# A fused chain of attention and MLP layers on eight cores: a step list for each engine

## What was changed

- The one list of steps becomes five lists, one for each engine, each in its own order. The order of fills, splits and loads is laid out anew.
- The context unit kv.0 is not split: its K and V are plain fp32 matmuls on the stage buffer and on the raw context.
- `out` and `down` are steps of one half of the tokens each. The last two sums (4 and 5) have their halves in two banks, the second in the third fill bank, so that add, stats, rstd and z of a half wait for that half alone.
- The value bias is stored in 16 scratch copies in HBM; each broadcast reads from all of them (16 x 8 partitions).
- The first warm matmuls work on a memset tile rather than on the identity that a DMA brings; counts go from 10 and 3 at the start to 13, 7 and 2, and from 23 and 9 at the last norm to 12 and 5.
- Epsilon is folded into `bn_aggr` (three more statistics columns), which takes out one VectorE instruction per half and norm. The masks and the key bias are prepared by GpSimd. x and the context come in a layout contiguous per partition, the context in a buffer of its own.

```diff
-def layer_steps():
-    s = norm_steps(0) + [("set_up",)] + [(kind, SELF, p) for p in range(KD) for kind in ("K0", "Q0")] + [("mask",), ("bias_keys",)]
...
-            for st in STEPS:
+            for st in STEPS["PE"]:
                 step(st)
...
+ORDER = {
+"SP": """
+    x masks.1 load.self.k small.0 load.self.q load.self.vo bv_raw load.kv.0 c load.kv.1 bv_store rows.0 small.1 load.cross.kv bv_rel.0 load.kv.2
...
+"PE": """
+    warm.13 turn.0 warm.7 Q0.1.0 K0.1.0 K0.1.1 Q0.1.1 S0.1.0 warm.2 S0.1.1 K.0 V0.1 V.0 T0.1.0 S0.1.2 O0.1.0 K.1 T0.1.1 S0.1.3 O0.1.1 T0.1.2 V.1
+    ctx0.1.0 O0.1.2 T0.1.3 O0.1.3 K0.2.0 K0.2.1 V.2 ctx0.1.1 out0.1 K.2 K.3 turn.1 V.3 Q0.2.0 V0.2 S0.2.0 Q0.2.1 K.4 S0.2.1 V.4 K.5 T0.2.0 S0.2.2
...
+    Q.7 PV.5 out.4.1 S.7 T.6 K.12 out.4.0 PV.6 out.5.0 T.7 out.5.1 out.6.1 PV.7 out.6.0 V.12 out.7.0 out.7.1 K.13 V.13 turn.4 K.14 Q.8 Q.9 S.8 V.15
...
+    S.13 Q.14 out.11.0 PV.12 out.11.1 S.14 T.13 Q.15 PV.13 out.12.1 S.15 T.14 out.12.0 out.13.0 PV.14 out.13.1 T.15 PV.15 out.14.0 out.14.1 out.15.0
+    out.15.1 warm.12 turn.5 warm.5 up.1.0 up.1.1 up.1.2 down.1.0.1 up.1.3 down.1.0.0 down.1.1.0 down.1.2.0 down.1.1.1 down.1.2.1 down.1.3.0 down.1.3.1
...
+"DVE": """
...
+    z.4 V.13 turn.4 lo.kv.15 S.8 bias.4 N.8 V.14 S.9 V.15 N.9 S.10 PV.8 N.10 PV.9 S.11 N.11 PV.10 S.12 N.12 PV.11 S.13 N.13 PV.12 S.14 N.14 S.15 PV.13
+    N.15 PV.14 PV.15 add.4.0 add.4.1 z.5.0 z.5.1 turn.5 bias.5 up.1.0 up.1.1 up.1.2 up.1.3 add.5.0 add.5.1
...
+PLAIN = {("kv", 0)}
+APART = 4
...
+        def acc_half(a, t):
+            return fill_bank[FILL_BANKS - 1][:, 0:D] if a >= APART and t == 1 else acc[:, t * D:(t + 1) * D]
...
+            def plain(out, weights, moving):
+                for j in range(KD):
+                    last = pe.matmul(out, weights(j), moving(j), start=(j == 0), stop=(j == KD - 1))
+                return last
...
-                    if st == named("warm")[0]:
-                        pe.wait_ge(small_loaded, DMA)
-                    for _ in range(key[1]):
-                        pe.transpose(PT[:, 0:P], const("ident"), const("ident"))
+                    if st == STEPS["PE"][0]:
+                        pe.wait_ge(set_up.sem, set_up.after("warm"))
+                    for _ in range(key[0]):
+                        pe.matmul(PT[:, 0:P], warm[:, :], warm[:, :], start=True, stop=True)
...
-                def add_eps(t):
-                    dve.wait_ge(mv_done.sem, mv_done.after(st + (t,)))
-                    dve.tensor_scalar(rstd[:, t:t + 1], mv[:, t, 1:2], EPS, None, ALU.add).then_inc(eps_done.sem, 1)
...
-                    dve.wait_ge(acc_full.sem, acc_full.after(st))
...
                     def add(t):
+                        dve.wait_ge(acc_full.sem, acc_full.after((a, t) if a >= APART else (a,)))
...
-                    for t in range(NT):
-                        last = three_halves(pe, acc[:, t * D:(t + 1) * D], lambda h, i: gT[h][:, 2 * f + i, t * P:(t + 1) * P],
+                    three_halves(pe, acc_half(a, t), lambda h, i: gT[h][:, 2 * f + i, t * P:(t + 1) * P],
...
+                    sp.dma_start(dram["bv_scratch"].rearrange("c (h n) -> h c n", n=HD1), bv_raw[:, 0, :].unsqueeze(1).to_broadcast([LAYERS * NH, COPIES, HD1]))\
...
+                                 dram["bv_scratch"][:, chunk * n:(chunk + 1) * n].unsqueeze(1).to_broadcast([COPIES, P // COPIES, n]))\
```

More of the change, by code:

```diff
@@ L78 @@
 EARLY_SMALL = SMALL["ln1_s"][0]
-ROW_PARTS = ((0, 2), (2, 4), (4, 8))
+ROW_PARTS = ((0, 1), (1, 4), (4, 8))
 ROWS = ("bv01", "bo01", "bv02", "bo02", "b02", "bo11", "bo12", "b12")
 BIASES = ("bo01", "bo02", "b02", "bo11", "bo12", "b12")
[L85 to L96, removed]
@@ L179 @@
[L179 to L199, removed]
@@ L213 @@
[L213 to L218, removed]
+ORDER = {
+"SP": """
+    x masks.1 load.self.k small.0 load.self.q load.self.vo bv_raw load.kv.0 c load.kv.1 bv_store rows.0 small.1 load.cross.kv bv_rel.0 load.kv.2
+    rows.1 bv_rel.1 load.kv.3 masks.2 load.kv.5 load.kv.4 bv_rel.2 load.cross.qo bv_rel.4 load.kv.6 load.kv.7 bv_rel.5 load.kv.8 bv_rel.3 load.w2.0.0
+    load.w1.0.0 load.w1.0.1 rows.2 load.w2.0.1 load.kv.9 load.qo.0 load.kv.10 load.qo.1 load.kv.11 load.qo.2 load.qo.5 load.qo.3 bv_rel.6 load.kv.12
+    load.qo.4 load.qo.6 load.qo.7 load.kv.13 load.kv.14 load.qo.8 load.qo.9 load.kv.15 load.qo.10 bv_rel.7 load.qo.12 load.qo.11 load.qo.13
+    load.w1.1.0 load.w2.1.1 load.qo.15 load.qo.14 load.w1.1.1 load.w2.1.0 y.0 y.1
@@ new lines, in named_step, with named @@
+def named_step(token):
+    return tuple(int(part) if part.isdigit() else part for part in token.split("."))
+STEPS = {engine: [named_step(token) for token in text.split()] for engine, text in ORDER.items()}
+def named(engine, *kinds):
+    return [st for st in STEPS[engine] if st[0] in kinds]
+UNITS = [st[1:] for st in named("SP", "load")]
+LO_BY_DVE = {st[1:] for st in named("DVE", "lo")}
+WIDTHS = {u: UNIT // 2 if u in (("self", "k"), ("self", "q")) else UNIT for u in UNITS}
+USES = {("self", "k"): [("K0", SELF, 0), ("K0", SELF, 1)], ("self", "q"): [("Q0", SELF, 0), ("Q0", SELF, 1)], ("self", "vo"): [("V0", SELF), ("out0", SELF)],
+        ("cross", "kv"): [("K0", CROSS, 0), ("K0", CROSS, 1), ("V0", CROSS)], ("cross", "qo"): [("Q0", CROSS, 0), ("Q0", CROSS, 1), ("out0", CROSS)]}
@@ new lines @@
+USES.update({("kv", g): [("K", g), ("V", g)] for g in range(LAYERS * PAIRS)})
+USES.update({("qo", g): [("Q", g), ("out", g, 0), ("out", g, 1)] for g in range(LAYERS * PAIRS)})
+USES.update({("w1", m, u): [("up", m, 2 * u), ("up", m, 2 * u + 1)] for m in range(2) for u in range(2)})
+USES.update({("w2", m, u): [("down", m, 2 * u + i, t) for i in range(2) for t in range(NT)] for m in range(2) for u in range(2)})
+LAST_USE = {u: max(uses, key=STEPS["PE"].index) for u, uses in USES.items()}
+PLAIN = {("kv", 0)}
@@ new lines, with accumulated @@
+CONTEXT_USES = [st for u in (("cross", "kv"), *(("kv", g) for g in range(LAYERS * PAIRS))) if u not in PLAIN for st in USES[u]]
+APART = 4
+FIRST_APART = ("out", PAIRS, 1)
+def accumulated(st):
+    if st[0] == "out0":
+        return st[1] - 1
+    return 3 + st[1] // PAIRS if st[0] == "out" else (2, 5)[st[1]]
+SUMS = {a: [st for st in STEPS["PE"] if st[0] in ("out0", "out", "down") and accumulated(st) == a] for a in range(len(BIASES))}
+ENDS = {}
+for _a, _sums in SUMS.items():
+    if _a < APART:
+        ENDS[_sums[-1]] = (_a,)
+    else:
+        ENDS.update({[st for st in _sums if st[-1] == t][-1]: (_a, t) for t in range(NT)})
@@ new lines, with fill_banks @@
+FILLS = [f for st in STEPS["PE"] for f in ([st + (p,) for p in range(KD)] if st[0] == "turn" else
+                                           [st] if st[0] in ("K0", "Q0", "V0", "ctx0", "K", "V", "Q", "up") else [])]
+SCORES = named("PE", "S0", "S")
+def fill_banks():
+    banks, before, latest = {}, {}, {}
+    for f in FILLS:
+        apart = f in named("PE", f[0]) and STEPS["PE"].index(f) > STEPS["PE"].index(FIRST_APART) or f[:2] == ("turn", 5)
+        n = FILL_BANKS - 1 if apart else FILL_BANKS
+        banks[f] = min(range(n), key=lambda bank: FILLS.index(latest[bank]) if bank in latest else -1)
+        before[f] = latest.get(banks[f])
+        latest[banks[f]] = f
+    return banks, before, latest[FILL_BANKS - 1]
@@ L230, in after, with halves @@
         return self.place[key]
-def named(*kinds):
-    return [st for st in STEPS if st[0] in kinds]
+def halves(st):
+    return st[2:] or range(NT)
 def each(steps, n):
@@ new lines, in build @@
+        acc_full = signal("acc_full", [ENDS[st] for st in STEPS["PE"] if st in ENDS])
+        x_added = signal("x_added", [(st[1], t) for st in named("DVE", "add") for t in halves(st)])
+        norms = [("stats", n) for n in range(len(BIASES))]
+        stats_done, mv_done, rstd_done = (signal(n, each(norms, NT)) for n in ("stats_done", "mv_done", "rstd_done"))
+        z_done, bias_done = signal("z_done", [(st[1], t) for st in named("DVE", "z") for t in halves(st)]), signal("bias_done", named("DVE", "bias"))
@@ L337, in build @@
         first_bias_done = sem("first_bias_done")
-        h_hi, h_lo = (signal(n, each(named("turn"), KD)) for n in ("h_hi", "h_lo"))
-        h_done = signal("h_done", [st + (p,) for st in named("turn") for p in reversed(range(KD))])
+        h_hi, h_lo = signal("h_hi", each(named("ACT", "turn"), KD)), signal("h_lo", each(named("DVE", "turn"), KD))
+        h_done = signal("h_done", [st + (p,) for st in named("DVE", "turn") for p in reversed(range(KD))])
         full = signal("fill_full", FILLS)
-        act_took = signal("act_took", [f for f in FILLS if f[0] in ("K", "Q", "Q0")])
@@ L352, in build @@
-        C_full = signal("C_full", named("PV"))
-        gelu_done, g_hi, g_lo = (signal(n, each(named("up"), 2)) for n in ("gelu_done", "g_hi", "g_lo"))
-        acc_full, x_added = signal("acc_full", named("add")), signal("x_added", each(named("add"), NT))
```

(167 more changed lines are left out.)

360 lines of the change are left out of this document (138 added, 222 removed), and 7 rows, old and new, of tables (SPLITS_BEFORE, WIDE).

## The program it belongs to

```python
def reference(x, ctx, mask_self, mask_cross, L0, L1):     # x, ctx: (32, 64, 256)
    # L0: three residual blocks, 16 heads of 16
    x = x + attention(LN(x) @ w_qkv + b_qkv, mask_self) @ w_ao + b_ao
    x = x + attention(LN(x) @ w_q + b_q, ctx @ w_kv + b_kv, mask_cross) @ w_co + b_co
    x = x + gelu_tanh(LN(x) @ w1 + b1) @ w2 + b2                     # 256 -> 1024 -> 256
    # L1: two wide cross-attentions, 16 heads of 128, each with one extra key
    for i in (1, 2):
        k = concat(ctx @ wk_i + bk_i, bias_k_i); v = concat(ctx @ wv_i + bv_i, bias_v_i)
        x = x + softmax(heads(LN(x) @ wq_i + bq_i) @ k.T / sqrt(128)) @ v @ wo_i + bo_i
    return x + gelu(LN(x) @ w_fc1 + b_fc1) @ w_fc2 + b_fc2
# scores * mask - 10000 * (1 - mask) ahead of each softmax of L0
```

## The kernel as it stood

| | value |
|---|---|
| median of 3 runs | 218.72 us |
| the profiled execution's own time | 218.39 us |
| its span (slowest core, of 212.5 to 216.4) | 216.4 us |
| PE (TensorE) busy | 196.7 us, 91% |
| DVE (VectorE), ACT (ScalarE), POOL (GpSimd) busy | 143.2, 135.3, 104.3 us |
| DMA | 27.65 MB, 128 GB/s on the mean, queue q1 42.4% of 16 engines |

### Profiler output for the unedited kernel

One profiled execution on the slowest core, in us unless ns is written; L12 is line 12 of the kernel. 1 busy time (PEld: TensorE's weight loads), 2 busy tenths in 40 slices (PEclk: granted clock), 3 DMA queues, 4 the chain that ended last, 5 costly groups with the idle time before them and its releaser, 6 DMA issues.

```text
span 216.4 us, 4324 instructions; the slowest of 8 cores (212.5 to 216.4 us)
## 1 busy us (share of the span) xinstructions
PE 196.7 (91%) x1677; PEld 184.1 (85%) x1677; DVE 143.2 (66%) x327; ACT 135.3 (63%) x271; POOL 104.3 (48%) x62
## 2 busy tenths in 40 slices
PE   1597979899979989999999999999999999988994
PEld 1586969888969879998899999997989999877993
DVE  2568974876988778997566556529377656546781
ACT  2356787045676648945778787696547977750830
POOL 2356669921340764599017462478920458316400
PEclk9999996999999999999999999999999999999999
DMA  4993999990202652667403335314673050000001
GB/s 91 227 269 63 244 351 227 215 364 14 97 22 78 183 216 61 222 197 263 126 3 142 105 114 180 92 33 170 196 192 100 3 185 14 0 0 3 2 0 48
DMA packets 9444, 27.65 MB, mean 128 GB/s; under 512 B 1040, under 2 KB 2256, under 8 KB 9424
## 3 DMA queue, kind: packets, MB, share of 16 engines
q1 hardware_dynamic: 9424, 27.38, 42.4%
HBM read 27.09 MB, written 0.28 MB: 127 GB/s over the span
## 4 chain that ended last, share of the span: by engine, by line
PE 64%; DVE 11%; POOL 8%; ACT 8%; DMA 3%; issue 3%; SPq 1%; DVEq 0%; ACTq 0%
PE fill L254 32%; PE acc L254 13%; PE C L1005 7%; POOL ring_lo L494 6%; PE S L984 4%; DMA stage<-in_w_units 3%; PE S L912 3%; ACT ring_hi L539 2%; PE PT L922 2%; PE PT L994 2%; DVE z L677 1%; POOL rstd L504 1%; PE C L934 1%; DVE stats L641 1%; DVE acc L809 1%
## 5 line engine op out<-in xcount | busy, mean ns | idle before, releaser
L494 POOL TENSOR_TENSOR ring_lo<-stage,ring_hi 128x1024 fp32r<-128x1024 f32 x38 | 92.1, 2436 | 88.7 <-ACT ring_hi L539 88.7
L539 ACT ACTIVATE ring_hi<-stage 128x1024 fp32r<-128x1024 f32 (+1 forms) x45 | 45.9, 1042 | 7.4 <-DMA stage<-in_w_units 7.3
L254 PE MATMUL fill<-hT_hi,ring_hi 128*128 128x256 f32 x108 | 33.3, 311 | 3.3 <-ACT hT_hi L552 2.7
L254 PE MATMUL fill<-hT_hi,ring_lo 128*128 128x256 f32 x108 | 31.2, 292 | 0.0
L254 PE MATMUL fill<-hT_lo,ring_hi 128*128 128x256 f32 x108 | 29.8, 294 | 0.0
L790 DVE SCALAR_TENSOR_TENSOR ctxT_lo<-C,small_sb,ctxT_hi 128x256 fp32r<-128x256 f32 x32 | 14.0, 480 | 19.0 <-ACT ctxT_hi L613 19.0
L254 PEld LDWEIGHTS fill<-hT_hi,ring_hi 128*128 128x128 f32 x108 | 21.5, 199 | 5.4 <-issue 2.6
L592 ACT ACTIVATE kT_early<-fill,bk_rel 128x256 f32<-128x256 f32 x28 | 11.8, 472 | 19.7 <-PE fill L254 19.7
L254 PEld LDWEIGHTS fill<-hT_hi,ring_lo 128*128 128x128 f32 x108 | 21.7, 201 | 0.0
L254 PE MATMUL fill<-ring_hi,c_hi 128*128 128x256 f32 x68 | 21.1, 310 | 0.5 <-DVE k L703 0.5
L254 PE MATMUL fill<-c_hi,ring_hi 128*128 128x256 f32 x68 | 20.1, 296 | 1.2 <-issue 0.9
(11 more groups left out here) (106 smaller groups left out, 478.8 us busy)
## 6 DMA issues: line engine op xcount, KB each, us to landing
stage<-in_w_units SPq DMA_DIRECT2D x43, 512.0 KB, 4.0
bv_rel<-bv_scratch SPq DMA_DIRECT2D x8, 256.0 KB, 7.2
stage<-in_w_units SPq DMA_DIRECT2D x2, 256.0 KB, 6.8
rows_sb<-in_rows SPq DMA_DIRECT2D x2, 256.0 KB, 10.1
rows_sb<-in_rows SPq DMA_DIRECT2D x1, 512.0 KB, 11.9
x_sb<-in_x SPq DMA_DIRECT2D x1, 256.0 KB, 3.5
heads<-in_cT SPq DMA_DIRECT2D x1, 256.0 KB, 7.9
out<-x_sb SPq DMA_DIRECT2D x2, 128.0 KB, 1.8
```

The costliest lines, as they stand in the source:

```text
L254: done = pe.matmul(out, weights(a, part), moving(b, part), start=(first and n == 0), stop=(last and n == len(products) - 1))
L494: pool.tensor_tensor(lo[:, 0:n_w], raw(key[0])[:, 0:n_w], hi[:, 0:n_w].bitcast(F32), ALU.subtract).then_inc(unit_lo[False].sem, 1)
L539: act.activation(unit(u)[0][:, 0:n_w], raw(u)[:, 0:n_w], ACT.Copy).then_inc(unit_hi.sem, 1)
```

## Expected

TensorE was taken to bound the dense stages, so only start, norms and end could shrink. Terms of -2.0, -0.5, -0.7, -1.2, +0.6 and -1.5 summed to -5.3 us, giving 213.4 us, range 207 to 219.

## Measured

The kernel now needs 2.9% less time.

The changed kernel takes 211.94 us (median of 4 runs, 211.76 to 212.96) against 218.55 us: ratio 0.971, 95% interval 0.966 to 0.976. The profiled execution took 211.76 us. Its slowest core spans 209.6 us instead of 216.4; the eight cores span 207.1 to 209.6.

A forecast was written before the change was run, and what follows sets the result against it.

The forecast's parts named there:

- the start: Start of the kernel: warm matmuls no longer wait for a DMA, -2 us; fewer transfers ahead of first use, -0.5 us.
- warm matmuls: First projections: TensorE at work from about 2 us on, so most of their slow-rate loss comes back, -2 us.
- load order: First loads: fewer transfers ahead of what is used first may give another -0.5 us.
- The unsplit unit: Context unit kv.0: its fp32 matmuls cost TensorE +0.6 us; GpSimd is freed of one 2.4 us subtraction.
- The order of fills: Before 100 us: the new order of fills should close some of the gaps, -1.5 us.
- Epsilon: Six layer norms: the epsilon step, 0.15 us twice per norm plus waits, leaves the chain, about -0.7 us in all.
- Two banks: Last norm, end, partly first store: first half's add and statistics run under the last sums' matmuls, -1.2 us.
- the rival: Dense stages: TensorE waits for low halves or ring slots, two or three 2.4 us subtractions exposed, 222 us; slower: chance 0.14.

## Looking back

### Why the prediction held, and which of its steps missed

The main cause is the order of the five queues in the first 90 us, built around one context unit (kv.0) that is used unsplit and so needs no low half. With the old order in all five queues, and everything else of the change in place, the kernel took 218.24 us, no faster than before within its interval; with the new order it takes 211.94. The unsplit unit is as needed: with the new order but this unit split, the kernel took 218.79 us. Half of what the order brings (3.3 of 6.8 us of median span) lies before the first residual add, and 2.0 more between the first and the third.

*"213.4 us, 207 to 219."* 211.94 us lies inside the range. The mechanism was right in part (PE's dense stages stay, waits at the start, the norms and the end shrink), but two terms of the sum were mis-sized, one too large (the start, 2.5 us against 0 to 1.4) and one too small (the order, 1.5 us against 5.4), so that its nearness to the result owes something to luck.

*The start, -2.5 us: warm matmuls -2, load order -0.5.* This step failed as a net gain. The faster projections are there (24 matmuls in 3.15 us at the full clock; 4.66 us on a core of the kernel with no warm matmuls at the start, which as a whole was some 1.6 us slower). But the new order moves the constants behind the first weights and puts more warm matmuls ahead of the projections. On the median core the first scores start at 14.4 us instead of 14.5; over four kernels with the same lists up to there it is 13.1 to 14.4, a gain of 0 to 1.4 us. The warm matmuls do little more than hold the line there. The load order was put at 0.5 us; with the old places of the constants, masks, rows and broadcasts the kernel took 214.87 us, 2.9 more. Most likely because a bias row landed later, at 31.5 us on the slowest core, and held up GpSimd's queue; weight units landed up to 3.6 us later as well.

*The unsplit unit, +0.6 us of PE time.* The price was right and beside the point: the 8 records of its K (4 fp32 matmuls) take 1.73 us in the chain, so K and V 3.5 us, where 3.4 was expected. The relief of GpSimd by one subtraction is not there in the sum (38 subtractions in both kernels, as VectorE took one fewer). What the step missed is that PE can run the unit while GpSimd still makes the low halves of the others. With it split in its place the kernel took 218.79 us, and with it split and moved later 216.38.

*The order of fills, -1.5 us before 100 us.* The direction was right and the size too small by more than 3 us: up to the third residual add the whole change gained 5.2 us, and the new lists against the old ones, all else as changed, 5.4, the load order's part included. The step counted idle PE time alone. It left out the granted clock. Between 14 and 42 us the kernel before had a granted clock of 0.92 to 0.94 on six of its cores (0.88 and 0.98 on the others), the changed one 0.99 to 1.00 on seven; 0.06 of 28 us is 1.7 us, an estimate from these rows. The mean granted clocks of all cores over all executions that the ratios use say about the same: 0.989 before, 0.989 with the old lists and 0.996 in the changed kernel, with mean spans of 215.0, 214.1 and 207.7 us; so, as far as the clock is on record, at most 1.5 of the 6.4 us that the lists bring is clock, an estimate. With kv.0 split the mean is 0.976 of 214.9 us: at most 4.2 of the 7.2 us lost. So a wait of PE can be paid twice, in itself and in slower matmuls behind it. The Trainium skill, "TensorE: Matmul & The Clock Gate", section "Part 1: The HAM clock gate (the "warmup" mystery)", tells of these two levels, 1.2 GHz for an idle and 2.4 GHz for a busy array; the trace agrees, with 12 matmuls in 1.43 us at one level and starts 0.21 us apart, instead of 0.12, at the other.

*Epsilon, -0.7 us.* Not settled, and in the old order too large. All changes but the new order, taken together, leave the stages to the third and fourth residual adds as they were within 0.02 us, though both contain a norm, and the stage to the second 0.3 us shorter. In the new order the way from the first add to z is 0.2 us shorter at norm 1, where nothing but this step changed on it. Over the six norms that makes some part of 1 us only where nothing else hides it; the step was not put back alone.

*Two banks, -1.2 us.* Right in the new order: with one bank for each of the last sums the last stage is 1.1 to 1.2 us longer. With the old order kept, all the other changes together, the two banks among them, shorten that stage by only 0.6 us.

*"Slower, if subtractions of 2.4 us are exposed, 222 us."* It did not come about, but something like it did when the unit was split again: 5.8 us of waiting behind GpSimd, though at the start and not in the dense stages that the rival named. The rival had the right mechanism, and that the lists avoid it is a large part of the gain. The Trainium skill, "PSUM — Partial Sum Buffer", section "Engine vs sequencer instructions", says that the queues of ScalarE, VectorE and GpSimd are strictly first in, first out, and that matmuls start in program order. The trace with the unit split agrees: the weights of self-attention's values were ready at 19.3 us, and their matmuls stood for another 3.8 us behind those of the unit's K, which waited until 23.1.

What stays open: how the 3.3 us before the first add divide between waits and clock, whether an order made for a split unit could do as well, and what the 16 copies bring. The broadcast of a bias chunk lands after 6.8 us instead of 9.1 in the first 60 us, but no run had one copy in the new order.

### What to carry to other kernels

Where every engine walks one list, a wait for a transfer can stand ahead of work that doesn't need it (with the old order a unit's rounding held up the exponential, and PE waited up to 3.2 us); give each engine a list of its own, and check in each queue what stands directly ahead of the instruction that PE waits for. Such lists are one design: undoing one part (the plain unit, or the places of the constants, rows and broadcasts in SyncE's list) cost 3 to 7 us, while the plain unit and all other side changes, in the old order, had brought 0.4 us. Five separate lists bring nothing by themselves either; they make room for an order that differs between engines. Milestones that the same work precedes in both kernels, as medians over the cores, tell the stages behind the second add apart to 0.1 us, where the total time varies by 1 us; the first stage varies by 2 to 6 us between cores, and its median is no better than some tenths.

### What the runs showed of the hardware

A granted clock of 1.00 at the start of a kernel can be an empty record. In the kernel before, the matmuls from 12 to 16.7 us of the slowest core start 0.21 us apart, the rate of the lower level, yet the window up to 14 us of that core reads

```profile
0.00:14.00 14.00, 6.77 (x29) 6.03 (x30) 6.30 (x17) 5.14 (x7) 3.92 (x10) 1.00 0.79 182
```

with a granted clock of 1.00 (third last number). The trace has no clock record of this core ahead of 16.9 us, and the view counts time without a record as full speed; the first record, at full speed, begins right behind these matmuls, and the next projection's start 0.12 us apart. Where there are records the two agree. Core 7 of the kernel before has half of full speed on record until 15.3 us, and its matmuls go from 0.21 to 0.12 us apart at 15.3; core 0 of the kernel without warm matmuls has its first record at 14.1 us, and the change of rate at 14.2. So ahead of a core's first clock record the rate must be taken from the starts of the matmuls.

And nearly all differences between cores arise early: the first add varies by 3.9 us over the cores of the kernel before, the stages from add 1 to add 3 by less than 0.1 us.
